# A 3x3 masked depthwise convolution in one pass: 25 places, four half-tile output buffers, and repeated loads between the kept ones

## The chip, the cores and the metric

One core of one Trainium2 chip. The metric is the device time of one execution in microseconds (us), the median of the runs shown. The profile is one further execution, taken by the hardware profiler.

## The reference, cut to what matters

`x` is 4 x 192 x 256 x 256, float32. For each of the four batches the mean of every channel goes through a small network, which gives each channel its own 3x3 filter; a mask leaves four taps: the three of the row above and the left neighbour. Each channel is then convolved with its filter.

```python
pooled = x.mean(axis=(2, 3))
t = pooled @ w1.T
t = gamma * (t - running_mean) * jax.lax.rsqrt(running_var + EPS) + beta
t = jax.nn.relu(t)
wt = t @ w2.T + b2
wt = wt.reshape(b * DIM, 1, K, K) * jnp.tile(MASK, (b, 1, 1, 1))
out = jax.lax.conv_general_dilated(x.reshape(1, b * c, h, w), wt, window_strides=(1, 1),
    padding=((1, 1), (1, 1)), feature_group_count=b * DIM, dimension_numbers=('NCHW', 'OIHW', 'NCHW'))
out = out + jnp.tile(bias, (b,))[None, :, None, None]
```

So every element of a batch must be read once for the mean before any element of it can be convolved.

## The kernel before

A tile is 128 partitions (64 channels x two halves of the image) by 8 rows of 256: 2048 elements a partition, 1 MiB. A batch is 48 tiles in three groups of 16; the four batches are 192 tiles, numbered `n` throughout.

**Loads.** SBUF has `S` = 24 places for input tiles. A batch's first `KEEP` = 21 tiles are loaded once, pooled and kept until they are convolved ("keep"). The other 27 are loaded for pooling alone ("pass") and loaded again for the convolution ("again"). So a batch has 75 loads. While batch b is convolved, the passes of batch b+1, the repeated loads of batch b and the kept loads of batch b+1 are issued, in the order that `steps()` writes out, all from SP's queue (L245), one after the other; ahead of each stand the waits that its place needs. A repeated or kept load waits in `freed(m)` until tile m is done (`done`, L212) and PE has read the last row of it for the next tile (`edge_done`, L214). A pass load waits until an earlier pass tile in its place was pooled.

**The convolution of a tile.** The upper four rows (`AF` = 1024 elements) have their three taps of the row above done by PE into PSUM, as matmuls with diagonal matrices (L420 to L424, all recorded under L377), twelve records a tile; PSUM has two such tiles. ACT's `start(n)` writes the bias into the first column of the whole output tile (L339) and bias plus the left tap into the rest (L340). DVE adds the three taps of the row above to the lower four rows, one after the other (L472), which raises `b_done`, and then adds PSUM to the upper four rows (L486), which raises `done`. ACT stores the lower half after `b_done` (L313) and the upper half after `done` (L316), 512 KB each, into ACT's queue. There are three whole output tiles; `start(n)` waits until both stores of tile n-3 have landed.

**Order on ACT.** For each tile n: `start(n + 1)`, then the pools that `POOLS[n]` lists (an ACTIVATE with an accumulator, L307, one or two for a tile while passes come in, one for a tile in the later part), then `store(n)`. At the last tile of a batch: the last pool, `hidden` (the network's first layer), `store`, the first set of taps, `start` of the next batch's tile 0. DVE sums the pooled values (`sum_groups`, L469) after the lower adds of a batch's last tile, PE computes the taps (`net`), and GpSimd builds the diagonal matrices from them (L295).

**PE** may write a PSUM tile again when DVE is done with the tile two before (`done`, L412).

Of the kernel before, what the change touches and what calls it, by code (L numbers as in the profile page):

```python
# [15 lines left out]
P = 128  # L16
# [22 lines left out]
S = 24  # L39
# [4 lines left out]
OUT = 3  # L44
BUSY = TPB - LEAD
BANK = 512
# [3 lines left out]
assert TPB % S == 0 and (OTHERS - LEAD) % PASS == 0 and PASS == 2 * LEAD  # L50


def ring(m):
    return (KEEP + (m if m < LEAD else (m - LEAD) % PASS)) % S
# [6 lines left out]
def steps():  # L61
# [23 lines left out]
def slot_of(load):  # L85
    kind, b, m = load
    return ring(m) if kind == "pass" else m if kind == "keep" else (KEEP + m) % S
# [33 lines left out]
def conv_kernel(nc, x, w1, gamma, beta, mean, var, w2, b2, bias, out):  # L121
# [4 lines left out]
    with ExitStack() as ctx:  # L126
# [27 lines left out]
        stored = [sem(f"stored{i}") for i in range(OUT)]  # L154
# [12 lines left out]
        started = sem("started")  # L167
        first_tap_done = sem("first_tap_done")
        edge_done = sem("edge_done")
        ps_full = sem("ps_full")  # L170
        b_tap1 = sem("b_tap1")
# [10 lines left out]
        def xt(n):  # L182
            return slot(n % TPB % S)
# [4 lines left out]
        def out_buf(n):  # L188
            return outs[:, n % OUT * FREE:(n % OUT + 1) * FREE]
# [9 lines left out]
        def above(n):  # L199
# [3 lines left out]
            return xt(n - 1)[:, (ROWS - 1) * W:] if n % TPB % S == 0 else None  # L203
# [4 lines left out]
        def _(sp):  # L208
# [7 lines left out]
            def load(what):  # L216
                kind, b, m = what
                s, _ = LANDS[what]
                if kind == "pass":
                    if m < LEAD:  # L220
                        if b == 1:
                            sp.wait_ge(pooled, order(0, "pass", OTHERS - PASS + m) + 1)
                        elif b > 1:
                            freed((b - 1) * TPB - LEAD + m)
# [8 lines left out]
                elif kind == "keep":  # L233
                    if b:
                        freed((b - 1) * TPB + S + m)
                    elif m < LEAD:
                        sp.wait_ge(pooled, order(0, "pass", OTHERS - LEAD + m) + 1)
                    i = m
                else:
                    i = KEEP + m  # L240
                    if m < PASS and b < B - 1:
                        sp.wait_ge(pooled, order(b + 1, "pass", OTHERS - PASS + m) + 1)
# [30 lines left out]
            for k in range(OUT):  # L273
                sp.wait_ge(stored[k], 32 * len(range(k, NT, OUT)))
# [25 lines left out]
        def _(act):  # L300
# [9 lines left out]
            def store(n):  # L310
                i = n % TPG
                act.wait_ge(b_done, n + 1)
                act.dma_start(out_g[n // TPG][:, i * FREE + AF:(i + 1) * FREE], out_buf(n)[:, AF:])\  # L313
                   .then_inc(stored[n % OUT], 16)
                act.wait_ge(done, n + 1)
                act.dma_start(out_g[n // TPG][:, i * FREE:i * FREE + AF], out_buf(n)[:, 0:AF])\  # L316
                   .then_inc(stored[n % OUT], 16)
# [12 lines left out]
            def start(n):  # L330
# [43 lines left out]
        @block.tensor  # L374
        def _(pe):
# [26 lines left out]
            for n in range(NT):  # L402
# [8 lines left out]
                if n >= 2:  # L411
                    pe.wait_ge(done, n - 1)  # L412
# [31 lines left out]
        def _(dve):  # L444
# [30 lines left out]
            for n in range(NT):  # L475
                ob, ps, x_n = out_buf(n), conv_ps[n % 2], xt(n)
                dve.wait_ge(started, n + 1)
                add_tap(ob[:, AF:], x_n[:, AF - W:FREE - W], n, 1).then_inc(b_tap1, 1)
# [36 lines left out]
```

## Time and profile before

| | |
|---|---|
| median of 3 runs | 1346.91 us (1342.91 to 1348.38) |
| the profiled execution | 1349.41 us, of it span 1346.6 us |
| busy in the span | PE 79%, DVE 71%, ACT 59%, GpSimd 2% |
| moved | 517.61 MB, mean 384 GB/s |
| granted TensorE clock, mean | 0.959 |

The span runs from the first instruction to the last. Batch 0 is convolved from about 133 us on, batch 1 from 449.3, batch 2 from 766.6, batch 3 from 1085.3, each stretch taken to the end of its last tile on DVE. A tile is "done" when its last DVE instruction ends. Idle time is put down to what ended it.

### The profile page before, as it was taken

How to read it: one execution, taken by the hardware profiler on the slowest of the kernel's cores; microseconds unless marked ns; L12 is line 12 of the kernel's file. 1: busy time of each engine (PE TensorE's matmuls, PEld its weight loads, DVE VectorE, ACT ScalarE, POOL GpSimd, SP SyncE). 2: the span in 40 equal slices, each digit the busy share in tenths (PEclk: the TensorE clock that was granted, in tenths of full speed). 3: DMA queues.
4: the chain of work that ended last, by engine and by line, in shares of the span. 5: the costliest groups of instructions: out<-in, count | busy, mean ns of one | idle time of the engine just before them, and what ended most of it. 6: DMA issues, size and time to landing. Idle time of an engine off the chain costs nothing.

```text
span 1346.6 us, 8077 instructions
## 1 busy us (share of the span) xinstructions
PE 1067.7 (79%) x2576; PEld 488.6 (36%) x2576; DVE 953.7 (71%) x782; ACT 794.9 (59%) x791; POOL 22.8 (2%) x43
## 2 busy tenths in 40 slices
PE   0003978878599898978599898888769989999998
PEld 0003533333244533433244443333234454444443
DVE  0000777765599777776498876776579978999998
ACT  6887778522677777823377767843267753344443
POOL 0000000000000000000000000000000000000000
PEclk9999999999799899999799899998989989999999
DMA  8999899999999999999999999999999979998555
GB/s 357 422 417 406 325 424 423 416 424 425 386 397 400 371 423 424 423 425 424 424 378 388 380 390 422 424 425 425 425 378 390 386 301 378 375 399 343 205 207 218
DMA packets 100429, 517.61 MB, mean 384 GB/s; under 512 B 11842, under 2 KB 12738, under 8 KB 61988
## 3 DMA queue, kind: packets, MB, share of 16 engines
q1 hardware_dynamic: 45092, 315.76, 58.1%
q10 hardware_dynamic: 55296, 201.35, 36.9%
q8 instruction: 20, 0.33, 0.1%
q14 instruction: 21, 0.17, 0.0%
HBM read 315.74 MB, written 201.33 MB: 384 GB/s over the span
## 4 chain that ended last, share of the span: by engine, by line
DMA 56%; PE 19%; DVE 12%; ACT 8%; SPq 2%; issue 2%; ACTq 1%
DMA out_dram<-outs 42%; PE conv_ps L377 18%; DMA slots<-x_dram 14%; DVE outs L472 9%; ACT outs L340 5%; DVE outs L486 3%; SPq L245 2%; ACT slots L307 2%; PE taps_ps L377 1%; ACT outs L339 1%; ACTq L313 0%; PE hid_ps L377 0%; ACTq L316 0%; ACT h_sb L322 0%; ACTq L335 0%
## 5 line engine op out<-in xcount | busy, mean ns | idle before, releaser
L377 PE MATMUL conv_ps<-slots,mats 128*128 128x510 f32 (+3 forms) x2328 | 1018.6, 596 | 128.4 <-DVE outs L486 127.9
L472 DVE SCALAR_TENSOR_TENSOR outs<-slots,taps,outs 128x1020 f32<-128x1020 f32 (+1 forms) x576 | 738.2, 1282 | 247.0 <-ACT outs L340 233.0
L377 PEld LDWEIGHTS conv_ps<-slots,mats 128*128 128x128 f32 x2328 | 447.1, 195 | 694.3 <-issue 687.1
L307 ACT ACTIVATE slots<-slots 128x2048 f32<-128x2048 f32 x192 | 364.4, 1898 | 67.8 <-DMA slots<-x_dram 67.8
L340 ACT ACTIVATE outs<-slots,bias_sb,taps 128x2040 f32<-128x2040 f32 x192 | 398.0, 2073 | 0.3
L339 ACT ACTIVATE outs<-bias_sb 128x8 f32<-128x8 f32 x192 | 41.4, 215 | 460.6 <-DMA out_dram<-outs 379.1
L486 DVE TENSOR_TENSOR outs<-outs,conv_ps 128x1024 f32<-128x1024 f32 x192 | 233.1, 1214 | 15.1 <-PE conv_ps L377 13.7
L377 PE MATMUL hid_ps<-w_sb 128*48 128x144 f32 x32 | 6.6, 395 | 116.9 <-ACT slots L307 116.9
L469 DVE TENSOR_REDUCE group_sums<-sums 128x3 f32<-128x48 f32 x4 | 0.8, 198 | 112.2 <-ACT slots L307 112.2
L377 PEld LDWEIGHTS hid_ps<-w_sb 128*48 128x48 f32 x32 | 5.6, 179 | 117.7 <-issue 116.9
L295 POOL TENSOR_SCALAR_AFFINE_SELECT mats<-taps 128x128 f32<-128x128 f32 x36 | 22.2, 638 | 1234.4 <-PE conv_ps L377 801.5
L307 ACT ACTIVATION_READ_ACCUMULATOR slots<-slots 128x1 f32 x192 | 35.8, 186 | 0.0
L377 PE MATMUL conv_ps<-halo,mats 128*128 128x255 f32 (+1 forms) x72 | 25.1, 500 | 9.4 <-DVE outs L486 8.4
L377 PEld LDWEIGHTS conv_ps<-halo,mats 128*128 128x128 f32 x72 | 16.5, 244 | 18.0 <-issue 15.4
L377 PE MATMUL taps_ps<-h_sb,w_sb 49*128 49x1 f32 x96 | 17.3, 345 | 1.8 <-ACT h_sb L322 1.8
L377 PEld LDWEIGHTS taps_ps<-h_sb,w_sb 49*128 49x128 f32 x96 | 17.0, 319 | 2.2 <-ACT h_sb L322 2.2
L377 PE MATMUL hid_ps<-group_sums,w_sb 128*48 128x1 f32 x48 | 2.7, 204 | 18.0 <-DVE group_sums L469 18.0
L447 DVE TENSOR_SCALAR bn<-bn 112x1 f32<-112x1 f32 x1 | 0.2, 154 | 14.9 <-DMA bias_sb<-bias_dram 14.9
L377 PEld LDWEIGHTS hid_ps<-group_sums,w_sb 128*48 128x48 f32 x48 | 2.4, 156 | 20.7 <-DVE group_sums L469 20.7
L328 ACT ACTIVATE taps<-taps_ps 128x4 f32<-128x4 f32 (+2 forms) x12 | 2.0, 166 | 6.1 <-PE taps_ps L377 5.8
L322 ACT ACTIVATE h_sb<-hid_ps,bn 48x1 f32<-48x1 f32 x8 | 2.8, 347 | 4.4 <-PE hid_ps L377 4.3
L307 ACT ACT_TABLE_LOAD x1 | 1.3, 1283 | 0.8 <-PEq L508 0.8
(18 smaller groups left out, 3.8 us busy)
## 6 DMA issues: line engine op xcount, KB each, us to landing
slots<-x_dram SPq DMA_DIRECT2D x300, 1024.0 KB, 9.8
out_dram<-outs ACTq DMA_DIRECT2D x384, 512.0 KB, 8.3
halo<-x_dram SPq DMA_DIRECT2D x12, 64.0 KB, 8.8
w_sb<-w_dram SPq DMA_DIRECT2D x2, 144.0 KB
w_sb<-w_dram SPq DMA_DIRECT2D x1, 72.0 KB
w_sb<-b_dram SPq DMA_DIRECT2D x2, 3.0 KB
bn<-gamma_dram SPq DMA_DIRECT2D x2, 0.2 KB
bn<-beta_dram SPq DMA_DIRECT2D x2, 0.2 KB
```

The source lines that it names most:

```text
L245: sp.dma_start(slot(s), x_dram(b, i)).then_inc(landed[s], 16)
L295: gp.affine_select(out=mats[:, m % MATS, :], in_=w.to_broadcast([P, P]), compare_op=ALU.is_equal, fill=0.0, base=0, pattern=[[-1, P]], cha ...
L307: act.activation(slot(s), slot(s), ACT.Copy, accum_out=sums[:, i // TPG, i % TPG:i % TPG + 1])\
L322: act.activation(h_sb[lo:lo + HID, :], hid_ps[lo:lo + HID, 0:1], ACT.Relu, scale=GAMMA[lo:lo + HID, :], bias=SHIFT[lo:lo + HID, :]).then_i ...
L328: act.activation(taps[:, b % 2, lo:hi], taps_ps[part][:, 0:hi - lo], ACT.Copy).then_inc(taps_set, 1)
L339: act.activation(rows(o, 0, ROWS, 0, 1), bias_sb[:, g:g + 1].to_broadcast([P, ROWS]), ACT.Copy)
L340: act.activation(rows(o, 0, ROWS, 1, W), rows(xt(n), 0, ROWS, 0, W - 1), ACT.Identity, scale=tap(n, 3), bias=bias_sb[:, g:g + 1]).then_inc ...
L377: return nc.tensor.matmul(out_ap, lhsT, rhs, start=start, stop=stop)
L447: V.tensor_scalar(VAR_EPS, VAR, EPS, None, ALU.add).then_inc(bn_set, 1)
L469: V.tensor_reduce(group_sums[:, :], sums[:, :, :], mybir.AxisListType.X, ALU.add).then_inc(summed, 1)
L472: return V.scalar_tensor_tensor(o, xr, tap(n, k), o, ALU.mult, ALU.add)
L486: V.tensor_tensor(ob[:, 0:AF], ob[:, 0:AF], ps[:, :], ALU.add).then_inc(done, 1)
```

## The change

`S` goes from 24 to 25 and with it `KEEP` from 21 to 22: a batch has 26 pass and 26 repeated tiles, 74 loads. Places are now taken in a ring over all tiles (`n % S`). The space comes from the output buffers: two for upper halves (`upper(n)`) and two for lower halves (`lower(n)`), each with its own semaphores for landed stores, take the place of three whole tiles.

ACT's `start(n)` now writes the lower half alone: bias plus the tap straight above. A new `move(n)` empties PSUM: it waits for the PSUM tile and for the upper half's place and writes PSUM plus bias to `upper(n)`; PE waits for `moved` instead of `done`. DVE adds taps 0, 2 and 3 to the lower half and then tap 3 to the upper half, which raises `done`.

ACT's order for a tile is now: `move(n)`; at tile 0 the second and third set of taps; the pools; `store_low(n)`; `start(n + 1)`; `store_up(n)`.

In `steps()`, after the passes come the first 11 repeated loads; the other 15 (`MIXED`) stand between the 22 kept ones. A kept load m of batch b waits for tile b*48 + m - 25.

```diff
-S = 24
+S = 25
...
-OUT = 3
+OUT = 2
 BUSY = TPB - LEAD
+MIXED = 15
...
-            todo = [("pass", b + 1, m) for m in range(LEAD, OTHERS)] + [("again", b, j) for j in range(OTHERS)]
-            todo += [("keep", b + 1, r) for r in range(KEEP)]
+            todo = [("pass", b + 1, m) for m in range(LEAD, OTHERS)]
+            todo += [("again", b, j) for j in range(OTHERS - MIXED)]
+
+            late = [("again", b, j) for j in range(OTHERS - MIXED, OTHERS)]
+            for r in range(KEEP):
+                todo.append(("keep", b + 1, r))
+                todo += late[MIXED * r // KEEP:MIXED * (r + 1) // KEEP]
...
-                at[(b - 1) * TPB + min(S + m + LATE, TPB - 1)].append(x)
+                at[min(b * TPB - S + m + LATE, b * TPB - 1)].append(x)
...
-                        freed((b - 1) * TPB + S + m)
+                        freed(b * TPB + m - S)
...
-            def store(n):
+            def store_low(n):
                 i = n % TPG
                 act.wait_ge(b_done, n + 1)
...
+            def store_up(n):
+                i = n % TPG
                 act.wait_ge(done, n + 1)
...
                 if n >= OUT:
-                    act.wait_ge(stored[n % OUT], 32 * (n // OUT))
+                    act.wait_ge(stored_low[n % OUT], 16 * (n // OUT))
...
-                o = out_buf(n)
-                act.activation(rows(o, 0, ROWS, 0, 1), bias_sb[:, g:g + 1].to_broadcast([P, ROWS]), ACT.Copy)
-                act.activation(rows(o, 0, ROWS, 1, W), rows(xt(n), 0, ROWS, 0, W - 1), ACT.Identity, scale=tap(n, 3),
+                act.activation(lower(n), xt(n)[:, AF - W:FREE - W], ACT.Identity, scale=tap(n, 1),
                                bias=bias_sb[:, g:g + 1]).then_inc(started, 1)
+
+            def move(n):
+                g = n % TPB // TPG
+                if n >= OUT:
+                    act.wait_ge(stored_up[n % OUT], 16 * (n // OUT))
+                act.wait_ge(ps_full, n + 1)
+                act.activation(upper(n), conv_ps[n % 2][:, :], ACT.Identity, bias=bias_sb[:, g:g + 1])\
+                   .then_inc(moved, 1)
...
-                last_of_batch = i == TPB - 1
+                move(n)
                 if i == 0:
                     set_taps(b, 1)
                     set_taps(b, 2)
-                if not last_of_batch:
-                    start(n + 1)
                 for what in POOLS[n]:
                     pool(what)
-                if last_of_batch and n < NT - 1:
+                store_low(n)
+                if i < TPB - 1:
+                    start(n + 1)
+                    store_up(n)
+                elif n < NT - 1:
                     hidden(b + 1)
-                    store(n)
+                    store_up(n)
                     set_taps(b + 1, 0)
                     start(n + 1)
                 else:
-                    store(n)
+                    store_up(n)
...
-                    pe.wait_ge(done, n - 1)
+                    pe.wait_ge(moved, n - 1)
...
-                add_tap(ob[:, AF:], x_n[:, AF - W:FREE - W], n, 1).then_inc(b_tap1, 1)
-                dve.wait_ge(b_tap1, n + 1)
-                add_tap(rows(ob, RA, ROWS, 1, W), rows(x_n, RA - 1, ROWS - 1, 0, W - 1), n, 0).then_inc(b_tap0, 1)
+                add_tap(rows(low, 0, r, 1, W), rows(x_n, RA - 1, ROWS - 1, 0, W - 1), n, 0).then_inc(b_tap0, 1)
                 dve.wait_ge(b_tap0, n + 1)
-                add_tap(rows(ob, RA, ROWS, 0, W - 1), rows(x_n, RA - 1, ROWS - 1, 1, W), n, 2).then_inc(b_done, 1)
+                add_tap(rows(low, 0, r, 0, W - 1), rows(x_n, RA - 1, ROWS - 1, 1, W), n, 2).then_inc(b_tap2, 1)
+                dve.wait_ge(b_tap2, n + 1)
+                add_tap(rows(low, 0, r, 1, W), rows(x_n, RA, ROWS, 0, W - 1), n, 3).then_inc(b_done, 1)
...
-                dve.wait_ge(ps_full, n + 1)
-                V.tensor_tensor(ob[:, 0:AF], ob[:, 0:AF], ps[:, :], ALU.add).then_inc(done, 1)
+                dve.wait_ge(moved, n + 1)
+                add_tap(rows(up, 0, RA, 1, W), rows(x_n, 0, RA, 0, W - 1), n, 3).then_inc(done, 1)
```

## Rows read from the trace of the kernel before

**Rows 1.** The page: GB/s in 40 slices, chain by line, stores' landing last.
```profile
GB/s 357 422 417 406 325 424 423 416 424 425 386 397 400 371 423 424 423 425 424 424 378 388 380 390 422 424 425 425 425 378 390 386 301 378 375 399 343 205 207 218
...
DMA out_dram<-outs 42%; PE conv_ps L377 18%; DMA slots<-x_dram 14%; DVE outs L472 9%; ACT outs L340 5%; DVE outs L486 3%; SPq L245 2%; ACT slots L307 2%; PE taps_ps L377 1%; ACT outs L339 1%; ACTq L313 0%; PE hid_ps L377 0%; ACTq L316 0%; ACT h_sb L322 0%; ACTq L335 0%
...
out_dram<-outs ACTq DMA_DIRECT2D x384, 512.0 KB, 8.3
```

**Rows 2.** Stretches: length, busy PE, PEld, DVE, ACT, POOL; clock, DMA share, GB/s.
```profile
449.30:766.60 317.30, 268.81 (x636) 120.49 (x636) 238.19 (x193) 196.57 (x197) 4.41 (x9) 0.95 1.00 407
...
1085.30:1346.60 261.30, 255.48 (x624) 119.29 (x624) 236.93 (x193) 105.68 (x100) 7.89 (x9) 0.98 0.77 300
...
360.00:449.00 89.00, 84.92 (x210) 38.52 (x209) 83.84 (x69) 69.79 (x70) 0.00 (x0) 0.98 1.00 392
677.00:766.00 89.00, 83.19 (x207) 36.86 (x205) 83.39 (x69) 69.08 (x68) 0.00 (x0) 0.99 1.00 385
994.00:1085.00 91.00, 84.27 (x210) 37.14 (x209) 83.80 (x69) 69.56 (x70) 0.00 (x0) 1.00 1.01 384
449.30:461.50 12.20, 12.20 (x46) 9.23 (x47) 5.09 (x5) 10.56 (x14) 3.22 (x5) 0.72 0.81 286
```

**Rows 3.** DMA queues from 294 to 324 us (q1 loads, q10 stores), loads' landing.
```profile
DMA packets 2331, 12.76 MB, mean 425 GB/s; under 512 B 257, under 2 KB 257, under 8 KB 1291
...
q1 hardware_dynamic: 1168, 8.52, 67.2%
q10 hardware_dynamic: 1163, 4.24, 34.5%
...
slots<-x_dram SPq DMA_DIRECT2D x7, 1024.0 KB, 35.1
```

**Rows 4.** Groups of instructions by line and form, whole span.
```profile
L472 DVE SCALAR_TENSOR_TENSOR outs<-slots,taps,outs 128x1020 f32<-128x1020 f32 x384 | 491.9, 1281 | 13.7
...
L340 ACT ACTIVATE outs<-slots,bias_sb,taps 128x2040 f32<-128x2040 f32 x192 | 398.0, 2073 | 0.3
...
L307 ACT ACTIVATE slots<-slots 128x2048 f32<-128x2048 f32 x192 | 364.4, 1898 | 67.8 <-DMA slots<-x_dram 67.8
...
L486 DVE TENSOR_TENSOR outs<-outs,conv_ps 128x1024 f32<-128x1024 f32 x192 | 233.1, 1214 | 15.1 <-PE conv_ps L377 13.7
L339 ACT ACTIVATE outs<-bias_sb 128x8 f32<-128x8 f32 x192 | 41.4, 215 | 460.6 <-DMA out_dram<-outs 379.1 <-DVE outs L486 77.1 <-issue 3.5
```

**Rows 5.** Timeline of DVE in batch 3: start, length, instruction.
```profile
1253.71 3.91 DVE L472 SCALAR_TENSOR_TENSOR outs<-slots,taps,outs 128x1024 f32<-128x1024 f32 x3
1257.54 1.21 DVE L486 TENSOR_TENSOR outs<-outs,conv_ps 128x1024 f32<-128x1024 f32 x1
1258.67 3.91 DVE L472 SCALAR_TENSOR_TENSOR outs<-slots,taps,outs 128x1024 f32<-128x1024 f32 x3
```

**Rows 6.** The PSUM add's line alone, from 1104.1 to 1343.6 us.
```profile
L486 DVE TENSOR_TENSOR outs<-outs,conv_ps x46: 1212/1212/1222, 1107.9 to 1342.3; 128x1024 f32<-128x1024 f32 x46
```

**Rows 7.** Timeline of ACT in the same tile of batch 3.
```profile
1258.78 0.34 ACTq L316 DMA_DIRECT2D out_dram<-outs  x1
1259.24 0.22 ACT L339 ACTIVATE outs<-bias_sb 128x8 f32<-128x8 f32 x1 [2.79 <-DVE outs L486]
```

**Rows 8.** Stores from 1240 to 1340 us: median landing last.
```profile
out_dram<-outs ACTq DMA_DIRECT2D x40, 512.0 KB, 2.7
```

**Rows 9.** Timeline of DVE: the first PSUM add of batches 0 and 1.
```profile
142.61 1.22 DVE L486 TENSOR_TENSOR outs<-outs,conv_ps 128x1024 f32<-128x1024 f32 x1 [3.48 <-PE conv_ps L377]
...
460.26 1.22 DVE L486 TENSOR_TENSOR outs<-outs,conv_ps 128x1024 f32<-128x1024 f32 x1 [3.25 <-PE conv_ps L377]
```

**Rows 10.** Timeline of ACT: the end of the first pool, batches 0 and 1.
```profile
139.27 0.19 ACT L307 ACTIVATION_READ_ACCUMULATOR slots<-slots 128x1 f32 x1
...
457.13 0.18 ACT L307 ACTIVATION_READ_ACCUMULATOR slots<-slots 128x1 f32 x1
```

**Rows 11.** Stores from 360 to 449 us: median landing last.
```profile
out_dram<-outs ACTq DMA_DIRECT2D x33, 512.0 KB, 7.7
```

More of the change, by code:

```diff
@@ L49, with ring, last_pass @@
 PARTS = ((0, TAPS), (TAPS, KH), (KH, GPB * TAPS))
-assert TPB % S == 0 and (OTHERS - LEAD) % PASS == 0 and PASS == 2 * LEAD
-def ring(m):
-    return (KEEP + (m if m < LEAD else (m - LEAD) % PASS)) % S
+assert PASS == 2 * LEAD
+def ring(b, m):
+    k = m if m < LEAD else (m - LEAD) % PASS
+    return (max(b - 1, 0) * TPB + KEEP + k) % S
+def last_pass(k):
+    return max(m for m in range(OTHERS) if (m if m < LEAD else (m - LEAD) % PASS) == k)
 def order(pb, kind, m):
@@ L86, in slot_of @@
     kind, b, m = load
-    return ring(m) if kind == "pass" else m if kind == "keep" else (KEEP + m) % S
+    if kind == "pass":
+        return ring(b, m)
+    return (b * TPB + (m if kind == "keep" else KEEP + m)) % S
 def counts():
@@ L153, in conv_kernel @@
         landed = [sem(f"landed{i}") for i in range(S)]
-        stored = [sem(f"stored{i}") for i in range(OUT)]
+        stored_up = [sem(f"stored_up{i}") for i in range(OUT)]
+        stored_low = [sem(f"stored_low{i}") for i in range(OUT)]
         const_in = sem("const_in")
@@ L167, in conv_kernel @@
         started = sem("started")
+        moved = sem("moved")
         first_tap_done = sem("first_tap_done")
@@ L170, in conv_kernel @@
         ps_full = sem("ps_full")
-        b_tap1 = sem("b_tap1")
+        b_tap2 = sem("b_tap2")
         b_tap0 = sem("b_tap0")
@@ L182, in xt, with upper, lower @@
         def xt(n):
-            return slot(n % TPB % S)
+            return slot(n % S)
         def rows(t, lo, hi, c0=0, c1=W):
             return t.rearrange("p (r w) -> p r w", w=W)[:, lo:hi, c0:c1]
-        def out_buf(n):
-            return outs[:, n % OUT * FREE:(n % OUT + 1) * FREE]
+        def upper(n):
+            return outs[:, n % OUT * AF:(n % OUT + 1) * AF]
+        def lower(n):
+            return outs[:, OUT * AF + n % OUT * (FREE - AF):OUT * AF + (n % OUT + 1) * (FREE - AF)]
         def tap(n, k):
@@ L202, in above @@
                 return halo[:, :]
-            return xt(n - 1)[:, (ROWS - 1) * W:] if n % TPB % S == 0 else None
+            return xt(n - 1)[:, (ROWS - 1) * W:] if n % S == 0 else None
         block = ctx.enter_context(nc.Block())
@@ L221, in load @@
                         if b == 1:
-                            sp.wait_ge(pooled, order(0, "pass", OTHERS - PASS + m) + 1)
+                            sp.wait_ge(pooled, order(0, "pass", last_pass(m)) + 1)
                         elif b > 1:
-                            freed((b - 1) * TPB - LEAD + m)
+                            freed((b - 1) * TPB + KEEP + m - S)
                     elif m < 2 * LEAD:
@@ L234, in load @@
                     if b:
-                        freed((b - 1) * TPB + S + m)
-                    elif m < LEAD:
-                        sp.wait_ge(pooled, order(0, "pass", OTHERS - LEAD + m) + 1)
+                        freed(b * TPB + m - S)
+                    elif m < PASS - (S - KEEP):
+                        sp.wait_ge(pooled, order(0, "pass", last_pass(m + S - KEEP)) + 1)
                     i = m
@@ L241, in load @@
                     if m < PASS and b < B - 1:
-                        sp.wait_ge(pooled, order(b + 1, "pass", OTHERS - PASS + m) + 1)
+                        sp.wait_ge(pooled, order(b + 1, "pass", last_pass(m)) + 1)
                     else:
@@ L273, in _ @@
             for k in range(OUT):
-                sp.wait_ge(stored[k], 32 * len(range(k, NT, OUT)))
+                sp.wait_ge(stored_up[k], 16 * len(range(k, NT, OUT)))
+                sp.wait_ge(stored_low[k], 16 * len(range(k, NT, OUT)))
         CONSTS = 16 * 14
@@ L308, in pool @@
                    .then_inc(pooled, 1)
-            def store(n):
+            def store_low(n):
                 i = n % TPG
                 act.wait_ge(b_done, n + 1)
-                act.dma_start(out_g[n // TPG][:, i * FREE + AF:(i + 1) * FREE], out_buf(n)[:, AF:])\
-                   .then_inc(stored[n % OUT], 16)
+                act.dma_start(out_g[n // TPG][:, i * FREE + AF:(i + 1) * FREE], lower(n))\
+                   .then_inc(stored_low[n % OUT], 16)
+            def store_up(n):
+                i = n % TPG
                 act.wait_ge(done, n + 1)
-                act.dma_start(out_g[n // TPG][:, i * FREE:i * FREE + AF], out_buf(n)[:, 0:AF])\
-                   .then_inc(stored[n % OUT], 16)
+                act.dma_start(out_g[n // TPG][:, i * FREE:i * FREE + AF], upper(n)).then_inc(stored_up[n % OUT], 16)
             def hidden(b):
```

3 lines of the change are left out of this document (2 added, 1 removed).

## The prediction

> **What bounds the kernel now.** The page comes first: its chain is 56% DMA (42% stores, 14% loads), and its GB/s line stands at 420 to 425 through most of batches 0 to 2, dips where batches meet, and falls to 205 to 218 in the last three slices [rows 1]. The stretches say what each dip is worth [rows 2]. Batch 1 takes 317.3 us at 407 GB/s. Its 75 loads and 48 stored tiles are 123 MiB, and at the 425 GB/s of a full stretch [rows 3] one MiB takes 2.47 us, so 303.8 us is the floor and 13.5 us are lost: in the late stretch, where only kept tiles are loaded, one for each finished tile (392, 385 and 384 GB/s in the three batches), and at the batch's start (286 GB/s over 12.2 us, 4.0 us lost). Batch 3 is another regime: nothing is loaded for a next batch, and PE is busy 255.5 of 261.3 us.
>
> Second, how the two queues share a full DMA: in 30 us the load queue moves 8.52 MB and the store queue 4.24 MB, with 1168 and 1163 packets [rows 3]. While loads are queued, stores get a third, and a tile of two stored halves takes 30 x 1.049 / 4.24 = 7.42 us, in which two tiles are loaded. The Trainium skill's page "DMA: Bandwidth & Descriptors", section "Queues, rings and completion order", has the engines take turns between queues by the packet; the trace agrees, with 1168 packets against 1163.
>
> Third, the durations [rows 4] and two timelines of the last batch. DVE's three chained adds and its PSUM add repeat every 4.96 us (1253.71 to 1258.67), back to back [rows 5]; over the batch the PSUM add starts 46 times in 234.4 us, 5.21 us a tile [rows 6]. ACT runs one tile ahead there: it starts the next output while DVE is still adding, so `start` is on nobody's path, and stores land in 2.7 us [rows 7, 8].
>
> **Fewer bytes.** One load less in each batch (74, not 75): 2.47 us each, where the DMA is the bound, in batches 0 to 2: -7.4 us. In batch 3, PE's, it is worth nothing.
>
> **The late stretch.** From tile 23 on the new order gives 22 kept and 15 repeated loads over 22 tiles, 1.68 a tile and 2.68 MiB with the store: 6.62 us of DMA, more than any engine needs for a tile. The queue should no longer run dry, and what the three late stretches miss of 425 GB/s comes back: 89 x (1 - 392/425) = 6.9, then 8.4 and 8.8 [rows 2], together -24.1 us. The other bound is nothing, if stores hold it back (a rival below). I take the whole.
>
> **The price of that order: SP's queue before tile 23.** SP issues in order. The first kept load now stands right behind repeated load 10, and it waits until tile 23 is done and PE has read its last row; 15 repeated loads whose places were freed long before queue behind it. Before, nothing stood between the repeated loads. When the last pass load is pooled, about halfway through tile 16, seven repeated loads are let go and about half a tile is still in flight: 7.5 MiB at the load queue's 8.52/30 = 284 GB/s take 27.7 us, which is 3.7 tiles at 7.42 us. Until tile 23 ends there are 7.5 tiles, so for about three to four of them the DMA only stores. A tile then takes the engines' 5.67 us (next part) with 2.47 us of DMA in it, and 3.2 us are idle. Upper bound: 3.75 tiles, 12.0 us a batch. Lower bound: stores never queue, all 7.5 tiles run at 5.67 us, and 42.5 us hold 37.1 us of work: 5.4 us. Stores come into this stretch with some places landed, so the first tiles run under 7.42 us; I take three tiles, 9.6 us, three times: +28.8 us.
>
> **ACT's new place in the loop.** `start(n+1)` now follows `store_low(n)`, which waits for DVE's third add of tile n. Before, it stood ahead of tile n's stores. DVE has only the upper half's add left to do meanwhile. The circle: three adds from first start to last end, 3.91 us [rows 5]; 0.03 us to ACT's issue, as from an add's end at 1258.75 to 1258.78 [rows 5, 7]; from the issue to the next ACTIVATE 0.46 us (1258.78 to 1259.24) [rows 7]; the `start`; as much as 0.03 us back. `start` is the old ACTIVATE on 1024 elements in place of 2040: from 8 to 2048 elements ACT goes from 0.215 to 1.898 us, 0.825 ns an element [rows 4], so 2.073 - 1016 x 0.000825 = 1.235 us; at the least it is half of 2.073. Sum 5.67 us, at the least 5.47. PE (255.5 us over 48 tiles, 5.3 us each at most [rows 2]) and DVE (four adds, some 5.1 us) fit inside. Batches 0 to 2 hide this behind 6.4 to 7.4 us of DMA a tile. In batch 3 there is no such cover: 46 x (5.67 - 5.21) = 21.2 us, and about 2 us where tile 1 now starts only after tile 0's PSUM is full: +23 us, at the least +14.
>
> DVE's upper add now reads SBUF: 1.281 us for the add with a tap against 1.214 us for the one that reads PSUM [rows 4], 0.07 us more a tile, within the 0.5 us that DVE still waits in the circle behind that add: 0, and 3 us in batch 3 if DVE were the bound. The Trainium skill's "VectorE: DVE Perf Modes", section "The TRN2 errata", has a PSUM source cost 62 cycles more than an SBUF one; by it the edit would save about 0.06 us a tile, an estimate, 3 us over batch 3, and the rows above point the other way. `move` has no row: between 1.04 and 1.235 us by the same ACTIVATE; I take 1.14. It runs while DVE does the lower adds, behind `store_up`, so it costs the circle nothing, and it frees PSUM for PE earlier, which gains nothing where PE isn't the bound. With pools ACT's own circle runs from the third add: 1.2 us to the upper add's end, 0.46 for `store_up`, 1.1 for `move`, 1.9 a pool [rows 4]: 6.5 us with two of them, with one inside 5.67; mixed as they are, 6.2, just under the DMA's 6.35 in the pass stretch: 0, and some 5 us a batch if the cover is gone.
>
> **The start of a batch.** `move(0)` stands first in ACT's order, and the pools, both later sets of taps and `start(1)` queue behind it. It waits for PE's first tile, full at 460.26 [rows 9]. Before, ACT used that time: the first pass tile was pooled at 457.3 [rows 10], and that lets SP go on. Now it is 460.3 + 1.14 + 0.4 + 1.9 = 463.8, 6.5 us later; batch 0 shows the same (142.6 against 139.5). The DMA has only the three early pass loads and the last stores then and is already short of work, so 6.5 us idle, three times: +19.5 us. Lower bound 12, if stores fill a third; upper 28, if the last repeated load, now behind the last kept one, also delays `move(47)`, behind which the last pool stands, by some 3 us.
>
> **Sum.** -7.4 - 24.1 + 28.8 + 23 + 19.5 = +39.8 us on the profiled run's 1349.4, 1389 us; that run stands 0.19% above the median, so 1387 us. All bounds together: +11 to +82 us, 1358 to 1428.
>
> **Rivals.** (1) Faster: the load queue never runs dry. Place: SP's queue between repeated load 10 and tile 23. If the tiles there come so fast that the seven free loads last, and the start's gap is filled from the same backlog, batches 0 to 2 keep only -31.5 us and batch 3 adds 23: 1338 us. For it: loads land 35 us after issue in the full stretch [rows 3], a deep queue. Against: that depth came from repeated loads that are now locked behind a kept one, and even at 5.67 us a tile 5.4 us are missing. It decides once idle time falls under about 3 us a batch.
>
> (2) Slower still: two places a half are too few. A lower half's place is needed again two tiles later, so two tiles take at least landing + 5.67 us. The late stretch's 6.62 us allows a landing of 7.6 us; before it was 7.7 us there, with three places [rows 11], and 8.3 us over the run [rows 1]. At 8.3 a tile takes 6.99 us, 0.37 x 24 x 3 = +27 us: 1414 us. For it: ACT already waits 379 us for stores [rows 4]. Against: with fewer stores queued each waits less (2.7 us in an idle DMA).
>
> (3) ACT's circle is hidden in batch 3 as well, if `start` were short enough that PE stays the bound (under 0.7 us): 1387 - 21 = 1366 us. Against: the 2.073 us of the row.
>
> (4) No net change: the gaps at their least, 5.4 and 2 us a batch, and batch 3 at +14: 1347 us.
>
> **Chances.** Forecast 0.53, (2) 0.20, (3) 0.07, (1) 0.13, (4) 0.07. A difference under 0.5% can't be told from none here. (1) is faster, (4) the same, the rest slower: 0.13, 0.07, 0.80. The range reaches from the edge of (1) to the far side of (2): 1341 to 1424 us; the forecast's own is 1358 to 1410.
>
> **What would show it.** Right: a batch-3 tile of 5.6 to 5.7 us, DVE waiting about 0.5 us for `start` each time; GB/s falling to about 190 for three tiles before tile 23 in each of batches 0 to 2, SP waiting for `done`; the first pool of a batch some 12 us after its first `start`; late stretches at 420 GB/s. Wrong: no dip before tile 23, a batch-3 tile under 5.3 us, or late stretches under 400 GB/s.

## The result and the profile after

The changed kernel takes 1441.74 us (median of 4 runs, 1437.61 to 1444.26) against 1347.64 us for the kernel before: a ratio of 1.069, 95% interval 1.066 to 1.073. The direction was forecast, the size was not: +94 us measured, +40 us forecast, and the time lies outside the range. A run more than 1.5% above the fastest of its kernel is left out of the medians below; that is one of x_start_early's four.

The page of the kernel after: the span, the GB/s in 40 slices, and the stores' median landing. It answers to [rows 1].

```profile
span 1435.7 us, 8300 instructions
...
GB/s 362 410 403 328 375 417 361 424 280 424 418 415 391 269 419 382 376 311 403 420 419 424 236 402 397 359 419 273 417 409 424 385 255 368 367 378 229 176 195 186
...
out_dram<-outs ACTq DMA_DIRECT2D x384, 512.0 KB, 7.9
```

Where batches 0 to 2 stood at 420 to 425 with one dip each, there are now several dips in each. Batch 1 cut by tiles shows which is which. The stretches of both kernels go to the end of the same tile on DVE: tiles 0–1, 2–16 (the pass stretch), 17–20, 21–25 (the gap), 26–44 (the late stretch), 45–47. Columns as in [rows 2]. First the kernel before:

```profile
449.30:466.60 17.30, 17.30 (x58) 11.47 (x59) 10.03 (x9) 12.75 (x16) 3.22 (x5) 0.80 0.87 327
466.60:563.00 96.40, 84.45 (x196) 36.50 (x194) 74.50 (x61) 72.88 (x74) 0.90 (x3) 0.98 1.02 424
563.00:592.00 29.00, 21.80 (x50) 8.87 (x48) 19.87 (x16) 13.08 (x13) 0.00 (x0) 1.00 1.02 425
592.00:627.80 35.80, 30.05 (x66) 13.40 (x66) 24.89 (x21) 9.78 (x9) 0.00 (x0) 0.90 1.02 424
627.80:750.50 122.70, 103.75 (x234) 45.04 (x234) 93.98 (x78) 75.99 (x75) 0.29 (x1) 0.94 1.00 398
750.50:766.60 16.10, 11.48 (x37) 5.21 (x36) 14.92 (x13) 12.09 (x13) 0.00 (x0) 0.91 0.99 385
```

and the kernel after, the same tiles:

```profile
469.60:494.80 25.20, 25.12 (x80) 16.54 (x81) 10.16 (x8) 11.54 (x16) 2.30 (x5) 0.83 0.64 236
494.80:596.80 102.00, 83.30 (x184) 36.41 (x183) 75.54 (x61) 76.71 (x76) 1.16 (x3) 0.93 0.98 386
596.80:626.40 29.60, 23.33 (x49) 9.38 (x48) 20.14 (x16) 9.64 (x11) 0.00 (x0) 0.94 1.02 425
626.40:655.40 29.00, 27.23 (x70) 12.77 (x69) 25.17 (x20) 12.33 (x11) 0.00 (x0) 1.00 0.70 258
655.40:783.10 127.70, 100.19 (x221) 42.55 (x220) 95.63 (x76) 79.30 (x75) 0.29 (x1) 0.96 1.02 421
783.10:809.40 26.30, 19.13 (x46) 7.89 (x44) 15.36 (x14) 13.39 (x16) 0.00 (x0) 0.82 0.88 343
```

A stretch's lost DMA time is its length times (1 − GB/s ÷ 425): for the pass stretch 102.0 x (1 − 386/425) = 9.4 us, where the kernel before lost 0.2. Done in the same way for all three batches that load for a next one, and summed over them (each sum holds to about 0.4 us, as the rates are rounded):

| lost DMA time, batches 0 to 2, us | before | after | difference | forecast |
|---|---|---|---|---|
| tiles 0–1 and 45–47 (where batches meet) | 17.8 | 47.6 | +29.8 | +19.5 |
| tiles 2–16 (pass stretch) | 2.3 | 24.2 | +21.9 | 0 |
| tiles 21–25 (gap) | 0.2 | 36.3 | +36.1 | +28.8 |
| tiles 26–44 (late stretch) | 23.3 | 4.8 | −18.5 | −24.1 |
| fewer bytes: 3 MiB at 425 GB/s, worked out | | | −7.4 | −7.4 |
| batch 3, longer | 261.3 | 283.9 | +22.6 | +23 |

The differences add up to +84.5 us of the 89.1 us by which the spans differ; 4.6 us are assigned to nothing.

**Batch 3** went as worked out. DVE's four adds of a tile, and then ACT, in one tile of it (start, length, instruction, idle time before), answering to [rows 5, 7]:

```profile
1308.38 5.11 DVE L503 SCALAR_TENSOR_TENSOR outs<-slots,taps,outs 128x1020 f32<-128x1020 f32 x4 [0.56 <-ACT outs L361]
1314.04 5.11 DVE L503 SCALAR_TENSOR_TENSOR outs<-slots,taps,outs 128x1020 f32<-128x1020 f32 x4 [0.56 <-ACT outs L361]
```

```profile
1312.33 0.34 ACTq L334 DMA_DIRECT2D out_dram<-outs  x1
1312.77 1.24 ACT L361 ACTIVATE outs<-slots,bias_sb,taps 128x1024 f32<-128x1024 f32 x1 [3.36 <-DVE outs L503]
1313.52 0.34 ACTq L340 DMA_DIRECT2D out_dram<-outs  x1
1313.96 1.11 ACT L369 ACTIVATE outs<-conv_ps,bias_sb 128x1024 f32<-128x1024 f32 x1
```

A tile takes 1314.04 − 1308.38 = 5.66 us, and DVE waits 0.56 us of it for `start`, which stands behind the lower half's store. ACT is idle 3.36 us ahead of it.

**The pass stretch** is what was not foreseen. From 508 to 597 us: the DMA's issues (median landing last), ACT's lines, and SP's wait (total, times, longest):

```profile
slots<-x_dram SPq DMA_DIRECT2D x20, 1024.0 KB, 8.3
out_dram<-outs ACTq DMA_DIRECT2D x26, 512.0 KB, 8.0
```

```profile
L361 ACT ACTIVATE outs<-slots,bias_sb,taps 128x1024 f32<-128x1024 f32 x13 | 16.1, 1237 | 10.6 <-DMA out_dram<-outs 8.5 <-DVE outs L503 2.1
L369 ACT ACTIVATE outs<-conv_ps,bias_sb 128x1024 f32<-128x1024 f32 x13 | 14.4, 1110 | 10.1 <-DMA out_dram<-outs 10.1
```

```profile
SPq L265 <- ACT slots L328: 82.9, 20, 11.8
```

SP waits 82.9 of 89 us for a pool, the pools stand on ACT behind `move` and `start`, and these wait 18.6 us for a store to land. These totals alone prove nothing: in the kernel before, from 476 to 563 us and with the DMA full, ACT waits 20.7 us for stores, and SP waits nearly as long for pools. But there no single wait of SP is over 7.1 us; here one takes 11.8:

```profile
SPq L245 <- ACT slots L307: 78.6, 21, 7.1
```

The loss comes in dips, not as a steady lack. The GB/s of the kernel after from 508 to 597 us in 40 slices of 2.2 us, and ACT ahead of the deepest dip, at 581 us:

```profile
GB/s 428 423 431 425 431 418 409 431 431 434 411 416 411 315 411 422 420 429 418 425 407 289 319 377 433 423 379 394 272 339 427 412 387 7 228 293 433 423 425 422
```

```profile
574.33 0.19 ACT L328 ACTIVATION_READ_ACCUMULATOR slots<-slots 128x1 f32 x1
...
578.24 1.24 ACT L361 ACTIVATE outs<-slots,bias_sb,taps 128x1024 f32<-128x1024 f32 x1 [3.71 <-DMA out_dram<-outs]
...
580.69 1.90 ACT L328 ACTIVATE slots<-slots 128x2048 f32<-128x2048 f32 x1
```

One pool ends at 574.5 us; `start` then waits 3.71 us for a store; the next pool, which lets the next load go, ends only at 582.6 us. Meanwhile the DMA runs empty, at 7 GB/s in the slice from 581.4 us. So a late store holds back not only the next output but the next load.

**Where batches meet**, batch 1 to 2: PE's last tile, ACT, and DVE's sum for the network.

```profile
796.54 8.35 PE L408 MATMUL conv_ps<-slots,mats 128*128 128x512 f32 x12 [3.34 <-DMA slots<-x_dram]
```

```profile
804.99 1.11 ACT L369 ACTIVATE outs<-conv_ps,bias_sb 128x1024 f32<-128x1024 f32 x1 [6.23 <-PE conv_ps L408]
805.07 0.34 ACTq L334 DMA_DIRECT2D out_dram<-outs  x1
806.01 1.90 ACT L328 ACTIVATE slots<-slots 128x2048 f32<-128x2048 f32 x1
...
811.43 1.24 ACT L361 ACTIVATE outs<-slots,bias_sb,taps 128x1024 f32<-128x1024 f32 x1
822.06 1.11 ACT L369 ACTIVATE outs<-conv_ps,bias_sb 128x1024 f32<-128x1024 f32 x1 [9.40 <-PE conv_ps L408]
```

```profile
808.03 0.20 DVE L500 TENSOR_REDUCE group_sums<-sums 128x3 f32<-128x48 f32 x1 [5.32 <-ACT slots L328]
```

The last repeated load lands late; PE waits 3.34 us for it and then takes 8.35 us for tile 47; `move(47)` waits for PE; the last pool stands behind `move(47)`, the sum behind the pool, and the whole next batch behind the sum. Then the same again at tile 0: `move(0)` waits 9.40 us, and the pools behind it let no load go.

**The gap**: SP from 627 to 655 us.

```profile
SPq L234 <- PE conv_ps L408: 37.7, 1, 37.7
SPq L265 <- DVE outs L503: 10.6, 2, 5.4
```

SP waits 37.7 us, begun before the stretch, for tile 23, then twice more for single tiles, one for each of the next kept loads. Tiles 22 and 23 run at 188 and 182 GB/s, nearly all of it stores.

### The profile page after: what moved, and what is told of

It is laid out like the page before. It is cut to its first block, busy times and chain, and to the rows that moved or that the text cites. A ratio compares the mean times of both kernels' runs of the same rounds, so it can differ in the third digit from the quotient of the medians.

```text
span 1435.7 us, 8300 instructions
## 1 busy us (share of the span) xinstructions
PE 1107.1 (77%) x2594; PEld 500.6 (35%) x2594; DVE 970.2 (68%) x782; ACT 820.3 (57%) x791; POOL 21.9 (2%) x43
## 4 chain that ended last, share of the span: by engine, by line
DMA 48%; DVE 22%; ACT 17%; PE 6%; issue 3%; SPq 2%; ACTq 2%; DVEq 0%
DMA out_dram<-outs 38%; DVE outs L503 22%; DMA slots<-x_dram 10%; ACT outs L361 7%; ACT slots L328 6%; PE conv_ps L408 5%; ACT outs L369 3%; SPq L265 2%; ACTq L334 1%; PE taps_ps L408 1%; PE hid_ps L408 0%; ACTq L358 0%; ACT h_sb L345 0%; DVEq L141 0%; ACTq L340 0%
## 5 line engine op out<-in xcount | busy, mean ns | idle before, releaser
L503 DVE SCALAR_TENSOR_TENSOR outs<-slots,taps,outs 128x1020 f32<-128x1020 f32 x768 | 968.0, 1280 | 319.3 <-ACT outs L361 276.5
L408 PE MATMUL conv_ps<-slots,mats 128*128 128x510 f32 (+3 forms) x2346 | 1056.0, 607 | 164.8 <-ACT outs L369 132.6
L408 PEld LDWEIGHTS conv_ps<-slots,mats 128*128 128x128 f32 x2346 | 457.9, 200 | 757.5 <-issue 703.5
L361 ACT ACTIVATE outs<-slots,bias_sb,taps 128x1024 f32<-128x1024 f32 x192 | 238.0, 1240 | 268.7 <-DVE outs L503 173.5
L369 ACT ACTIVATE outs<-conv_ps,bias_sb 128x1024 f32<-128x1024 f32 x192 | 213.8, 1114 | 296.5 <-DMA out_dram<-outs 219.8
L408 PE MATMUL conv_ps<-halo,mats 128*128 128x255 f32 (+1 forms) x72 | 26.5, 522 | 13.8 <-ACT outs L369 11.8
L408 PE MATMUL taps_ps<-h_sb,w_sb 49*128 49x1 f32 x96 | 17.8, 350 | 1.8 <-ACT h_sb L345 1.8
```

What stands on the lines that cost most here:

```text
L361: act.activation(lower(n), xt(n)[:, AF - W:FREE - W], ACT.Identity, scale=tap(n, 1), bias=bias_sb[:, g:g + 1]).then_inc(started, 1)
L369: act.activation(upper(n), conv_ps[n % 2][:, :], ACT.Identity, bias=bias_sb[:, g:g + 1])\
L408: return nc.tensor.matmul(out_ap, lhsT, rhs, start=start, stop=stop)
L503: return V.scalar_tensor_tensor(o, xr, tap(n, k), o, ALU.mult, ALU.add)
```

## The experiments

Each kernel changes the lines shown. Ratios are to the kernel before, with 95% intervals. Batch lengths are compared with those of the kernel after: 469.6, 339.9, 342.4 and, to the last tile's end, 280.6 us.

### The order alone, undone: x_mix0

```diff
-MIXED = 15
+MIXED = 0
```

> The changed kernel with MIXED = 0: all 26 repeated loads ahead of the kept ones, as in the order before; nothing else undone. Theory (SP's order costs: the gap before tile 23, and the last tile's repeated load that comes late): the gap of 11.5 us a batch goes and the batch's end gets some 5 us shorter, the late stretch loses its 6.5 us again, about -8 to -10 us a batch, so 25 to 30 us less than the changed kernel, some 1415 us. Rival (two places a half are too few, the order is only where it shows): within 8 us of the changed kernel.

Measured: 1451.38 us, 1.077 (1.071 to 1.084), 10 us slower than after. Batch 1's gap and late stretch:

```profile
633.00:670.00 37.00, 28.22 (x64) 12.02 (x63) 25.25 (x20) 11.72 (x10) 0.00 (x0) 0.95 1.02 424
670.00:800.50 130.50, 104.88 (x240) 45.10 (x239) 95.76 (x77) 79.92 (x77) 0.70 (x1) 0.95 0.98 363
```

The gap is gone, as the theory had it, and the last three tiles of batch 1 take 7 us less. But the late stretch now loses 130.5 x (1 − 363/425) = 19 us a batch, where the kernel before lost 7.8 with the same order of loads. So both sides missed: the theory had 1415 us, and the rival had less than 8 us either way. The order is not what makes this change lose: with these buffers and this order on ACT, mixing more than pays for its gap. Why the late stretch loses so much without it, places or ACT's order, no run with `MIXED = 0` separates.

### ACT's circle: x_start_early

```diff
                 move(n)
                 ...
+                if i < TPB - 1:
+                    start(n + 1)
                 for what in POOLS[n]:
                     pool(what)
                 store_low(n)
                 if i < TPB - 1:
-                    start(n + 1)
                     store_up(n)
```

> The changed kernel with start(n+1) right behind move(n), ahead of the pools and of store_low(n), so that it no longer waits for DVE's third add of tile n. Theory (ACT's circle is the bound in batch 3): a tile of batch 3 falls from 5.66 to 5.1 to 5.2 us, PE's pace, 20 to 24 us less in batch 3; batches 0 to 2 stay within 5 us each, for there start then waits for the store of tile n-1 with the pools behind it: about 1420 us. Rival (two places a half): start stands longer before the pools in every loaded stretch, batches 0 to 2 lose 5 us or more each and eat the gain: 1435 us or more, batch 3 faster all the same.

Measured: 1471.58 us (three runs), 1.091 (1.081 to 1.102), 30 us slower than after. Batch 3 did gain: 272.5 us to its last tile, with DVE back to back there:

```profile
1359.75 18.83 DVE L504 SCALAR_TENSOR_TENSOR outs<-slots,taps,outs 128x1020 f32<-128x1020 f32 x15
```

Four adds in 4 x 18.83/15 = 5.02 us a tile, against 5.66. But the other batches lost 11 to 19 us each. ACT's wait for a lower store rose from 93.6 to the following (total, times, longest), while that for an upper store fell from 219.8 to 105.6:

```profile
ACT outs L361 <- DMA out_dram<-outs: 346.9, 116, 5.7
```

The pass stretch ran at 377 and the late one at 381 GB/s; over three batches the late stretch, which had lost 4.8 us, lost 45.4. `start(n+1)` needs the place that `store_low(n-1)` empties; asked for it earlier, with two places, ACT stands still ahead of the pools. So the rival, that two places a half are too few, was at work.

### Where batches meet: x_first_pools and x_last_pool

```diff
-                move(n)
-                if i == 0: set_taps(b, 1); set_taps(b, 2)
-                for what in POOLS[n]: pool(what)
+                if i == 0:
+                    set_taps(b, 1); set_taps(b, 2)
+                    for what in POOLS[n]: pool(what)
+                    move(n)
+                else:
+                    move(n)
+                    for what in POOLS[n]: pool(what)
```

> The changed kernel with the first tile of a batch doing both later sets of taps and its pools ahead of move(0). Theory (the pools behind move(0) hold back SP's next pass loads): three times about 6.5 us less, 1422 us, the first pool of batch 1 ends about 6 us after the batch's first start and not 13. Rival (that idle time is made up in the pass stretch, which ACT paces anyway): less than 6 us in all.

Measured: 1431.76 us, 1.062 (1.056 to 1.068): 10 us won, half of what was expected. Tiles 0–1 lose 8.0, 5.7 and 5.3 us in place of 11.6, 11.2 and 12.0, and the first pool of batch 1 starts 2.4 us behind the first `start`, where the kernel after needed 11.8 us at batch 2. Tiles 0–1 of batch 1:

```profile
465.50:485.30 19.80, 19.74 (x67) 14.20 (x68) 10.17 (x8) 11.03 (x15) 2.31 (x5) 0.77 0.86 302
```

Part of the gain is lost again: the pass stretches lose 28.9 us, not 24.2, and batch 3 became 7 us longer. There `start` waits 14.8 us for lower stores from 1138 to 1290 us, against 0.8 in the same tiles of the kernel after; why these land too late is not known.

```diff
-                move(n)
+                if i < TPB - 1:
+                    move(n)
                 ...
                 for what in POOLS[n]: pool(what)
+                if i == TPB - 1:
+                    move(n)
```

> The changed kernel with the last tile of a batch doing its pool ahead of move(47). Theory (the pool stands behind move(47), which waits for PE; PE itself is late because the repeated load of tile 47 now comes last): the pool comes 5 us earlier, but the network's matmuls stand behind tile 47's on PE, so only about 3 us a batch come off: 1433 us. If ACT's order alone were the cause: 5 us or more a batch, 1426 us. If neither matters: no change.

Measured: 1425.06 us, 1.057 (1.051 to 1.063): 17 us won, twice what was expected, and the time that had been named for the case that ACT's order alone is the cause. PE at the same place as above:

```profile
791.06 5.41 PE L411 MATMUL conv_ps<-slots,mats 128*128 128x512 f32 x12 [3.09 <-DMA slots<-x_dram]
796.39 0.55 PE L411 MATMUL hid_ps<-group_sums,w_sb 128*48 128x1 f32 x12
```

PE still waits for the late load, but the network follows tile 47's matmuls at once, where the kernel after needed 3.39 us more for `move`, pool and sum. That is the 3 us a batch that was expected. Of the other 2 us a batch, 0.9 are tile 47's matmuls, which took 19.6 us over the three meetings in place of 22.4; the rest was not taken apart.

### More places: x_places3

```diff
-S = 25
+S = 24
-OUT = 2
+OUT = 3
```

> The changed kernel with three places for each half (OUT = 3) and 24 input places (S = 24), as many bytes of SBUF; order, ACT's circle and DVE's part stay. Theory A (two places are too few in the pass stretch and at the batch's end, where ACT's pools wait behind a store that has not landed): idle DMA in tiles 2 to 16 falls from 9 us a batch to under 3, ACT's wait of 313 us for stores to under 100, and with the one load more a batch (2.5 us) the time is about 1425 us. Theory B (ACT's circle with the pools in it sets the pace there, whatever the stores do): tiles 2 to 16 keep their 8 to 9 us, the time is 1440 to 1455 us.

Measured: 1407.99 us, 1.044 (1.040 to 1.047): 34 us won, although each batch has one load more again. The pass stretch of batch 1:

```profile
489.30:587.00 97.70, 84.10 (x190) 35.80 (x189) 75.56 (x61) 78.91 (x79) 1.96 (x3) 0.97 1.02 420
```

It loses 1 us, not 9; over three batches 3.1, not 24.2. There are still waits of ACT for stores in it (14.3 us from 500 to 587 us, against 18.6; over the whole run 209 us, not under 100 as theory A had it), and the stores land later, 13.4 us against 8.0. But now the DMA is full while ACT waits. With two places it was not.

The SBUF for the third places is that of the 25th input place, so this run undoes that part of the change as well, and no run separates the two. With 24 input places 12 repeated loads stand ahead of the first kept one, not 11; the gap loses 26.3 us, not 36.3, and that is part of the 34.

### Shorter pools: x_half_pool

```diff
-                act.activation(slot(s), slot(s), ACT.Copy, accum_out=...)
+                act.activation(slot(s)[:, 0:AF], slot(s)[:, 0:AF], ACT.Copy, accum_out=...)
```

This kernel leaves half of the elements out of each mean.

> The changed kernel with each pool over 1024 of a tile's 2048 elements (left out: half of the elements of each mean), 1.05 us of ACT instead of 1.9; all waits and transfers stay. Theory B (ACT's circle with the pools in it paces tiles 2 to 16): their idle DMA falls from 9 us a batch to under 3, and the batch's start and end get 3 us shorter: about 1415 us. Theory A (stores that have not landed pace them): tiles 2 to 16 keep 7 us or more, only the 3 us at the seam come off: 1432 us.

Measured: 1428.64 us, 1.057 (1.052 to 1.062): 13 us won. ACT's lines from 500 to 589 us, in the pass stretch:

```profile
L328 ACT ACTIVATE slots<-slots 128x1024 f32<-128x1024 f32 x22 | 22.9, 1046 | 0.0
L361 ACT ACTIVATE outs<-slots,bias_sb,taps 128x1024 f32<-128x1024 f32 x13 | 16.1, 1240 | 18.3 <-DMA out_dram<-outs 11.1 <-DVE outs L503 7.2
L369 ACT ACTIVATE outs<-conv_ps,bias_sb 128x1024 f32<-128x1024 f32 x13 | 14.5, 1113 | 17.1 <-DMA out_dram<-outs 17.0
```

Pools that take 17 us less gave ACT's wait for stores 9.5 us more, and the fifteen tiles of the stretch still took 102.0 us. But the DMA moved more in them: at 407 GB/s the stretch loses 4.3 us in batch 1, and 14.5 us over three batches, where the kernel after lost 24.2. Shorter pools give back some 40% of this loss, a third place nearly all of it. Neither theory held alone: the pools' work and the landing of stores stand in the same circle.

### The order alone, done: x_before_mix

The kernel before, with `MIXED = 15` and the lines of `steps()` alone:

```diff
-            todo = [("pass", b + 1, m) for m in range(LEAD, OTHERS)] + [("again", b, j) for j in range(OTHERS)]
-            todo += [("keep", b + 1, r) for r in range(KEEP)]
+            todo = [("pass", b + 1, m) for m in range(LEAD, OTHERS)]
+            todo += [("again", b, j) for j in range(OTHERS - MIXED)]
+            late = [("again", b, j) for j in range(OTHERS - MIXED, OTHERS)]
+            for r in range(KEEP):
+                todo.append(("keep", b + 1, r))
+                todo += late[MIXED * r // KEEP:MIXED * (r + 1) // KEEP]
```

> The kernel before with the order alone: 15 of its 27 repeated loads between the kept ones, nothing else. Theory (the order takes 7 us a batch from the late stretch and puts 10 to 12 us before tile 24, and the last tile's repeated load comes last): 3 to 5 us more a batch, about 1360 us. Rival (the order is a gain, the cost is all in ACT's order and the places): the late stretch's 7 us a batch come back, 1327 us.

Measured: 1356.8 us (10 runs), 1.006 (1.005 to 1.008). Tiles 21–25 of batch 1:

```profile
595.70:624.60 28.90, 25.86 (x62) 12.76 (x63) 24.74 (x21) 12.10 (x11) 0.00 (x0) 0.94 0.81 323
```

The gap is there with whole output tiles and the old order on ACT as well, at 28.9 x (1 − 323/425) = 6.9 us, and the late stretch, at 416 GB/s, gives most of it back. Where batches meet it loses 6.6 us more over three batches. The order alone costs 8 us.

### Both, and the rest: x_places3_early, x_full3

Three places a half, with `start(n + 1)` where x_start_early has it:

> Three places a half, 24 input places, and start(n+1) right behind move(n). Theory A (with two places, the early start only moved the wait for a store in front of the pools): with three, the early start pays: batch 3 falls by 12 to 20 us against the changed kernel, batches 0 to 2 by 5 to 10 us each: about 1395 us. Theory B: batches 0 to 2 stay at 340 us, only batch 3 gains: 1425 us or more.

Measured: 1373.36 us, 1.018 (1.014 to 1.021): 35 us less than with three places alone, 24 of them in batch 3. The edit that cost 30 us with two places wins 35 with three. The pass stretch now:

```profile
478.40:574.30 95.90, 83.59 (x184) 37.01 (x183) 75.57 (x62) 75.50 (x75) 2.60 (x3) 0.93 1.02 424
```

x_full3 adds both edits where batches meet:

```diff
-                move(n)
+                if 0 < i < TPB - 1:
+                    move(n)
                 ...
+                if i < TPB - 1:
+                    start(n + 1)
                 for what in POOLS[n]: pool(what)
+                if i in (0, TPB - 1):
+                    move(n)
                 store_low(n)
                 if i < TPB - 1:
-                    start(n + 1)
                     store_up(n)
```

> Three places a half, 24 input places, start(n+1) early, and at a batch's first tile the pools, at its last tile the pool, ahead of move. Theory (what is left above the kernel before is the order of pool and move at the batches' seams, 9 us more idle DMA in tiles 0 and 1, and SP's gap before tile 24): 8 to 10 us less a batch than three places with the early start (1373 us): 1345 to 1349 us, as the kernel before. Rival (the seam is PE's, which empties PSUM later than DVE did): less than 4 us a batch, 1362 us or more.

Measured: 1345.76 us (12 runs), 0.999 (0.997 to 1.001): 28 us less, and level with the kernel before. The time of the kernel before is reached with ACT still emptying PSUM and the order of loads still mixed, but with 24 input places again. The gap has not gone; batch 1's:

```profile
590.00:620.70 30.70, 27.99 (x72) 13.10 (x71) 25.04 (x21) 12.79 (x11) 0.00 (x0) 1.00 0.88 351
```

It loses 16.8 us over three batches, and the late stretch, which loses 2.3 in place of the 23.3 of the kernel before, pays for it.

### Fewer mixed: x_full3_mix8 and x_before_mix8

Eight repeated loads between the kept ones, in place of 15, and each ahead of its kept load; once on x_full3, once on x_before_mix:

```diff
-MIXED = 15
+MIXED = 8
 ...
-                todo.append(("keep", b + 1, r))
                 todo += late[MIXED * r // KEEP:MIXED * (r + 1) // KEEP]
+                todo.append(("keep", b + 1, r))
```

> The same with 8 repeated loads between the kept ones, not 15, each ahead of its kept load. Theory (19 free repeated loads last to about tile 24, so the gap goes, and 29 loads over the rest still fill the late stretch): the 5 to 6 us of the gap go, the late stretch gives back 2 to 3: 3 to 4 us less a batch, 1335 us. Rival (fewer mixed loads cost the late stretch as much as the gap gives): no difference of 5 us.

Measured: 1324.73 us (5 runs), 0.984 (0.982 to 0.987), faster than both kernels. Batch 1's pass stretch, gap, late stretch and last tiles:

```profile
463.20:555.40 92.20, 81.78 (x192) 36.60 (x191) 75.66 (x60) 74.03 (x73) 2.61 (x3) 0.98 1.02 424
584.00:619.70 35.70, 28.62 (x68) 13.35 (x67) 25.17 (x21) 11.46 (x10) 0.00 (x0) 0.95 1.02 424
619.70:735.80 116.10, 100.84 (x237) 43.78 (x236) 94.96 (x77) 77.31 (x74) 1.30 (x1) 1.00 1.02 420
735.80:753.70 17.90, 10.12 (x35) 4.71 (x34) 15.12 (x13) 13.35 (x15) 0.00 (x0) 0.90 1.02 423
```

All of them are at the full DMA's rate, the gap and the late stretch at once. The gain on x_full3, 21 us, is twice what was expected: 16.6 us of DMA time come back in the gap, as much as was lost there, and another 7 in the last three tiles, where the last repeated load no longer stands behind the last kept one. The run changes the number and the order together, so which of them does it is open.

> The kernel before with 8 of its 27 repeated loads between the kept ones, each ahead of its kept load, nothing else. Theory: the late stretch's 7 to 8 us of idle DMA a batch fall to 2 or 3 with no gap before tile 24: 4 us less a batch, 1336 us, faster than the kernel before. Rival (any mixing holds the queue up as 15 did): 1350 us or more.

Measured: 1342.66 us (12 runs), 0.998 (0.996 to 1.000): the order alone wins 5 us at most on the kernel before, not the 12 that were expected. The gap is gone here too, but the late stretch of batch 1 stays at 405 GB/s.

## Why the prediction was wrong

**The step that failed** is the cover in the pass stretch: pools in ACT's circle were put at 6.2 us, "just under the DMA's 6.35", and costed at 0. A tile takes 102.0/15 = 6.8 us there, and the stretch costs 21.9 us over three batches, not 0 and not the "5 us a batch if the cover is gone". The sum had taken ACT's instructions one after another and left out that `move` and `start` each wait for a store. With those waits in the circle ACT is late, pools are late, SP issues late, and the DMA, which sets the length, runs empty. x_places3 shows it: with a third place and the pools as they were, the pass stretch goes from 386 to 420 GB/s. The pools' work counts in the same circle: halved, with two places, it gives back 9.7 of the 24.2 us lost there (x_half_pool). That x_places3 has one input place less was not tried by itself; but every one of SP's waits in that window is for a pool, and the dip at 581 us follows a `start` that waits for a store.

Rival (2) named the cause, but priced it in the late stretch. There the lower halves landed in 7.9 us (median, 690 to 780 us), a tile took 127.7/19 = 6.72 us, and the DMA stayed at 421 GB/s and lost next to nothing. A reason that fits, and was not tested: with more bytes for each tile (2.68 MiB) a late store hides behind loads already issued, while each load of the pass stretch waits for a pool. It is not a property of the late stretch as such, for in x_start_early, with the same loads, that stretch fell to 381 GB/s.

**Where batches meet** the mechanism was right and the size short: +29.8, with 28 as the bound. The first pool ended 825.2 − 811.4 = 13.8 us behind the first `start`, about 12 forecast. The term that was too small is the other end: `move(47)` behind the late load was put at 3 us, in the bound alone. x_last_pool won 17 us in three batches, 5.6 us each.

**The gap** was +36.1, at the upper bound (36), not at 28.8: three tiles of idle DMA were taken, 3.75 were the limit. In batch 1 the stretch has 188 and 182 GB/s in two whole tiles, as forecast (190), and 259 to 333 GB/s in the three on either side. The three tiles rested on stores that come in with some places landed; x_before_mix, with three whole output tiles, lost 8.0, 6.9 and 7.6 us in it, the kernel after about 12 a batch.

**The late stretch** gave 18.5 of the 24.1 us back: 421 GB/s as forecast, but the last three tiles count with the seam, and lose there.

**Batch 3** was right to 0.4 us: 5.66 us a tile against 5.67, the `start` 1.240 against 1.235, `move` 1.11 against 1.14. Of the 22.6 us, 21.2 are the longer tiles (5.66 against 5.21, 47 times) and about 1 is tile 0, for which 2 had been set. The Trainium skill's "ScalarE: Activation LUTs", section "What ACT_TABLE_LOAD costs", has 186 ns, 0.833 ns an element and some 93 ns for each operand that is a column of values: 1.225 us for `start`, an estimate from that page, and the trace's 1.240 agrees.

**DVE's upper add** was put 0.07 us a tile above the PSUM add. In x_start_early's batch 3, where DVE sets the pace, a tile takes 5.02 us against 4.96 before [rows 5]: +0.06. The rule weighed against it, 62 cycles more for a PSUM source ("VectorE: DVE Perf Modes" of the Trainium skill, section "The TRN2 errata"), would have made it some 0.06 us shorter, an estimate from that page. The measurement decides: it isn't so for this pair of instructions, which differ in their operation as well as in the source.

In all, the 44.7 us between the forecast's 39.8 and the 84.5 found are 21.9 in the pass stretch, 10.3 where batches meet, 7.3 in the gap, 5.6 in the late stretch and −0.4 in batch 3. By the chain of kernels, 34 us of the loss go back with a third place for each half and one input place less, 35 with the early `start`, 28 with the order where batches meet, and the mixed order costs 8 when done alone. These depend on their order: the early `start` alone costs 30.

## What to carry to other kernels

Count an engine's circle with its waits, not only its instructions: where one queue holds both what waits for stores and what lets loads go, a missing output buffer can starve the loads. A total of waits does not tell harm from harmless: ask whether the DMA is full meanwhile. Before moving an instruction that waits ahead of others on its engine, look at the first and the last tile of each round, where its wait is longest.

## What the chip showed that I had not expected

A store's landing is not a constant of the store. The same 512 KB land in 2.7 us beside an idle DMA, in 8.0 us with two places at 386 GB/s, and in 13.4 us with three places at 424 GB/s; the kernel before, with three whole tiles, had 10.4 us at 424 GB/s (478 to 562 us). With the third place each store took longer and the DMA was fuller. So a landing read in one schedule, as the 8.3 us of rival (2), is not a price for another.

PE's clock can make a late load dearer. For tile 47 of batch 1, behind the wait of 3.34 us, and for the same tile in x_last_pool, behind one of 3.09 us, the stretches were (clock third from the end):

```profile
796.50:804.90 8.40, 8.35 (x12) 3.28 (x12) 4.78 (x4) 1.24 (x1) 0.00 (x0) 0.64 0.73 277
```

```profile
791.00:796.50 5.50, 5.44 (x14) 2.31 (x15) 4.10 (x5) 3.17 (x4) 0.00 (x0) 1.00 0.94 359
```

The same twelve matmuls took 8.35 us at 0.64, which is mostly the lower of the two levels, 1.2 GHz, and 5.41 us at the full 2.4 GHz. The two waits are nearly alike. In both kernels the clock had been low two tiles sooner, too, at tile 45 behind a wait of 5.83 and 6.14 us: 0.69 from 776 to 783 us in the kernel after, 0.58 from 771 to 778 us in x_last_pool. And this is one meeting of three: at the ends of batches 0 and 2 tile 47's matmuls took 6.9 and 7.1 us in the kernel after, 7.1 us both times in x_last_pool, and in the kernel before 5.3 us at 1.00 at all three. What decides which tile pays was not tried.
